# Dequantisation by smaller units, interleaved passes, and a tail in column halves, in an attention and feed-forward kernel

### Which function is being tuned?

```python
x = layernorm(x + attention(x))     # 32 heads of 16, causal, softmax, output projection Wo
x = layernorm(x + ffn(x))           # all in float32

def ffn(x):                         # M = 1792 hidden features, D = 512
    Wg, Wu, Wd = (NF4_CODE[q] * absmax_of_its_block_of_64 for each matrix)
    return (silu(x @ Wg.T) * (x @ Wu.T)) @ Wd.T

def layernorm(x): return (x - mean(x)) / sqrt(var(x) + 1e-5)
```

### Which lines change?

The units become finer at both ends: tile 0 in a quarter, a quarter and a half, the last tile in thirds (gate, up and down columns), so 21 units in place of 18. The side buffers and the buffers for scales are picked and released by tile, with columns of their own for each unit. ScalarE alternates passes of one unit with the first passes of the next. The lists `FILLS` are new, and there is no longer a call of `fill` between the late instructions of the head normalisation nor inside the token normalisations. Turned tokens go to two banks and are copied in two parts. The last normalisation takes its root from ScalarE. The down products of token tile 0 are held back by one tile, those of token tile 1 by four, the latter in two column halves.

`BENT_BY_DVE` is an empty tuple, and the code for it does nothing.

```diff
-UNITS = [(tile, n * TILE // 2, TILE // 2) for tile in range(HALVED) for n in range(2)]
-UNITS += [(tile, 0, TILE) for tile in range(HALVED, MT)]
+UNITS = [(0, 0, TILE // 4), (0, TILE // 4, TILE // 4), (0, TILE // 2, TILE // 2)]
+UNITS += [(tile, n * TILE // 2, TILE // 2) for tile in range(1, HALVED) for n in range(2)]
+UNITS += [(tile, 0, TILE) for tile in range(HALVED, MT - 1)]
+UNITS += [(MT - 1, n * D, D) for n in range(3)]
...
-HELD = 3
-HIDDEN = HELD + 2
+HELD = 1, 4
+HIDDEN = HELD[1] + 2
...
-        return [(u, *bend) for u in range(len(UNITS)) for bend in self.BENDS]
+
+        steps = [(0, "a", 0), (0, "b", 0)]
+        for u in range(len(UNITS)):
+            steps += [(u, "a", 1), (u + 1, "a", 0), (u, "a", 2), (u + 1, "b", 0), (u, "a", 3)]
+        return [(u, chain, n) for u, chain, n in steps
...
-        return self.side[:, u % SIDES, 0:UNITS[u][2]]
+        tile, start, width = UNITS[u]
+        return self.side[:, tile % SIDES, start:start + width]
...
-        if u >= LOADED:
-            sp.wait_ge(self.scaled, u - LOADED + 1)
-        sp.dma_start(self.scales[:, u % LOADED, 0:width], self.scales_in[tile, :, start:start + width]).then_inc(
-            self.scales_loaded[u % LOADED], 16)
+        if tile >= LOADED:
+            sp.wait_ge(self.scaled, last_unit(tile - LOADED, start + width) + 1)
+        sp.dma_start(self.factors(u), self.scales_in[tile, :, start:start + width]).then_inc(self.scales_loaded[u], 16)
...
         to = self.aside(u) if chain == "a" else self.place(u)
         if first:
             act.wait_ge(self.codes_loaded[u], 16)
-            if chain == "a" and u >= SIDES:
-                act.wait_ge(self.joined, u - SIDES + 1)
+            if chain == "a" and UNITS[u][0] >= SIDES:
+                tile, start, width = UNITS[u]
+                act.wait_ge(self.joined, last_unit(tile - SIDES, start + width) + 1)
...
+                act.wait_ge(self.bent["a", 0], u + 1)
...
-            act.wait_ge(self.bent, self.bends(u, chain, n - 1))
+            act.wait_ge(self.bent[chain, n - 1], u + 1)
...
 FILLS = {
     'act': [
-        19, 5, 5, 6, 4, 1, 2, 1, 8, 2, 1, 2, 5, 2, 3, 2, 5, 3, 5, 2, 3, 4, 0, 0,
+        23, 6, 6, 7, 4, 0, 2, 0, 7, 3, 0, 3, 1, 3, 7, 1, 4, 3, 3, 4, 4, 11, 1, 2,
     ],
     'dve': [
-        0, 0, 0, 0, 0, 1, 0, 0, 0, 1, 0, 0, 0, 0, 0, 0, 0, 0, 1, 2, 0, 0, 0, 3, 0, 0, 0, 3, 0, 0, 0, 0, 3, 0,
-        0, 0, 2, 1, 0, 1, 2, 0, 0, 0, 1, 0, 0, 2, 0, 1, 2, 0, 6, 3, 0, 1, 3, 4, 3, 0, 2, 5, 1, 0,
+        0, 0, 0, 0, 0, 0, 0, 0, 0, 1, 0, 0, 0, 0, 0, 0, 1, 0, 0, 2, 0, 0, 0, 4, 0, 0, 0, 3, 0, 0, 0, 0, 5, 0,
+        0, 1, 1, 1, 0, 1, 1, 1, 4, 0, 4, 0, 3, 4, 1, 0, 6, 2, 2, 1, 2, 7, 0, 5,
     ],
 }
...
-            load_wqk(0)
-            for half in range(2):
+            def load_first(half):
                 ks = slice(KT // 2 * half, KT // 2 * (half + 1))
+                sp.dma_start(wqk[:, 0, 0, ks], w_qk[0, 0, :, ks]).then_inc(first_loaded[half], 16)
                 sp.dma_start(x_in[:, ks], x_t[:, ks]).then_inc(x_loaded[half], 16)
+
+            load_first(0)
+            load_first(1)
             sp.dma_start(bqk[:], b_qk).then_inc(bqk_loaded, 16)
             load_wqk(1)
+            deq.load_codes(sp, 0)
             load_wqk(2)
-            deq.load_codes(sp, 0)
+            deq.load_codes(sp, 1)
             load_wqk(3)
...
-            for n in range(2 * QT):
+            for n in range(QT):
                 root(n)
...
             for t in range(QT):
                 fill()
-                act.wait_ge(xt_done, t + 1)
-                nc.scalar.activation(xt[:, :, t * P:(t + 1) * P], ps_x[t][:].rearrange("p (k n) -> p k n", k=KT),
-                                     ACT.Copy).then_inc(xt_copied, 1)
+                for half, bank in enumerate((ps_x[t], ps_o[t])):
+                    act.wait_ge(xt_done, 2 * t + half + 1)
+                    nc.scalar.activation(xt[:, 2 * half:2 * half + 2, t * P:(t + 1) * P],
+                                         bank[:, 0:2 * P].rearrange("p (k n) -> p k n", k=2),
+                                         ACT.Copy).then_inc(xt_copied, 1)
...
             fill()
+            for n in range(QT, 2 * QT):
+                act.wait_ge(moments_done, n + 1)
+                nc.scalar.activation(rs[:, 0, n:n + 1], moments[:, n, 1:2], ACT.Sqrt, bias=consts[:, 0:1],
+                                     scale=1.0).then_inc(root_done, 1)
...
-            def normalise_heads(f, cols=slice(0, L)):
-                first, n = cols.start == 0, f + (cols.start > 0)
-                fill()
-                if first:
-                    dve.wait_ge(pv_done, 2 * f + 2)
-                    if f >= 2:
-                        dve.wait_ge(at_done, f - 1)
+            def invert_sums(f, cols=slice(0, L)):
+                if f >= 2:
+                    dve.wait_ge(at_done, f - 1)
                 sums = ps_o[f % 2][:, L + cols.start:L + cols.stop]
                 nc.vector.reciprocal(inverses[:, f % 2, cols], sums).then_inc(inverted, 1)
-                fill()
+
+            def normalise_heads(f, cols=slice(0, L)):
+                n = f + (cols.start > 0)
                 dve.wait_ge(inverted, n + 1)
                 nc.vector.tensor_tensor(at_t[:, f, cols], ps_o[f % 2][:, cols], inverses[:, f % 2, cols],
                                         ALU.mult).then_inc(at_done, 1)

-            def measure(n):
-                dve.wait_ge(z_done, n + 1)
-                nc.vector.bn_stats(stats[:, n], y[:, n % QT]).then_inc(stats_done, 1)
-                dve.wait_ge(stats_done, n + 1)
-                nc.vector.bn_aggr(moments[:, n], stats[:, n]).then_inc(moments_done, 1)
+            def measure(n, part=0, cols=slice(0, D)):
+                nc.vector.bn_stats(stats[:, n, part], y[:, n % QT, cols]).then_inc(stats_done, 1)
+
+            def add_attention(t):
+                dve.wait_ge(bo_added, QT)
+                dve.wait_ge(o_done, t + 1)
+                nc.vector.tensor_tensor(y[:, t], ps_x[t][:], y[:, t], ALU.add).then_inc(z_done, 1)
+                dve.wait_ge(z_done, t + 1)
+                measure(t)
+                dve.wait_ge(stats_done, t + 1)
+                aggregate(t, 1)
+
+            def aggregate(n, parts):
+                nc.vector.bn_aggr(moments[:, n], stats[:, n, 0:parts]).then_inc(moments_done, 1)
+                dve.wait_ge(moments_done, n + 1)
+                nc.vector.tensor_scalar(rs[:, 2, n:n + 1], moments[:, n, 1:2], EPS, -0.5, ALU.add, ALU.mult).then_inc(newton, 1)

             def normalise(n):
-                variance, root, factor, inverse = (rs[:, k, n:n + 1] for k in range(4))
+                root, negative, factor, inverse = (rs[:, k, n:n + 1] for k in range(1, 5))
+                if n >= QT:
+                    dve.wait_ge(root_done, n - QT + 1)
+                    nc.vector.reciprocal(root, rs[:, 0, n:n + 1]).then_inc(rs_done, 1)
                 dve.wait_ge(rs_done, n + 1)
-                nc.vector.scalar_tensor_tensor(factor, root, variance, root, ALU.mult, ALU.mult).then_inc(newton, 1)
                 dve.wait_ge(newton, 3 * n + 1)
-                nc.vector.tensor_scalar(factor, factor, -0.5, 1.5, ALU.mult, ALU.add).then_inc(newton, 1)
+                nc.vector.scalar_tensor_tensor(factor, root, negative, root, ALU.mult, ALU.mult).then_inc(newton, 1)
                 dve.wait_ge(newton, 3 * n + 2)
-                nc.vector.tensor_tensor(inverse, root, factor, ALU.mult).then_inc(newton, 1)
+                nc.vector.scalar_tensor_tensor(inverse, factor, 1.5, root, ALU.add, ALU.mult).then_inc(newton, 1)
                 dve.wait_ge(newton, 3 * n + 3)
                 nc.vector.tensor_scalar(y[:, n % QT], y[:, n % QT], moments[:, n, 0:1], inverse, ALU.subtract,
                                         ALU.mult).then_inc(x1_done, 1)
...
+            fill()
+            dve.wait_ge(pv_done, 2)
+            invert_sums(0)
+            fill()
             normalise_heads(0)
             merge(3)
             for f in range(1, KT - 1):
+                fill()
+                dve.wait_ge(pv_done, 2 * f + 2)
+                invert_sums(f)
+                fill()
                 normalise_heads(f)
-            for t in range(QT):
-                normalise_heads(KT - 1, slice(t * P, (t + 1) * P))
-            for t in range(QT):
-                fill()
-                dve.wait_ge(bo_added, QT)
-                dve.wait_ge(o_done, t + 1)
-                nc.vector.tensor_tensor(y[:, t], ps_x[t][:], y[:, t], ALU.add).then_inc(z_done, 1)
-                measure(t)
-                fill()
-                normalise(t)
+            fill()
+            dve.wait_ge(pv_done, QUADS)
+            invert_sums(KT - 1, early)
+            normalise_heads(KT - 1, early)
+            invert_sums(KT - 1, late)
+            normalise_heads(KT - 1, late)
+            add_attention(0)
+            normalise(0)
+            fill()
+            add_attention(1)
+            normalise(1)
```

(165 more changed lines are left out.)

12 lines of the change are left out of this document (6 added, 6 removed).

### Where does the old version spend its time?

The page is one execution under the profiler, slowest core; times in us unless marked ns, Lnnn a source line. Parts: engine busy times, 40 slices in busy tenths (PEclk is TensorE's granted clock), DMA queues, the critical chain, the costliest instruction groups (busy, mean ns, idle before and its releaser), DMA issues.

```text
span 161.5 us, 2585 instructions; the slowest of 8 cores (159.0 to 161.5 us)
## 1 busy us (share of the span) xinstructions
PE 144.7 (90%) x1024; PEld 103.1 (64%) x1024; DVE 115.7 (72%) x152; ACT 121.6 (75%) x116; POOL 22.9 (14%) x44
## 2 busy tenths in 40 slices
PE   7999999999977999992899998999999999999910
PEld 7987787555554664331897874787667766778400
DVE  5446999978877997298731999729698378891462
ACT  3039998987996699998879999979999999800000
POOL 7300000430821333303300000000000000000020
PEclk9999999999999999998589999999999999999995
DMA  6799989999999997059190254640515600000011
GB/s 103 233 304 294 352 208 378 336 164 295 335 319 328 322 350 251 5 213 329 60 350 21 49 174 170 196 177 18 145 58 187 195 0 0 4 0 2 0 65 65
DMA packets 7787, 28.47 MB, mean 176 GB/s; under 512 B 992, under 2 KB 992, under 8 KB 7520
## 3 DMA queue, kind: packets, MB, share of 16 engines
q1 hardware_dynamic: 7776, 28.32, 55.6%
HBM read 27.79 MB, written 0.52 MB: 175 GB/s over the span
## 4 chain that ended last, share of the span: by engine, by line
PE 55%; DVE 26%; ACT 9%; issue 5%; POOL 2%; POOLq 0%; DVEq 0%; ACTq 0%
PE ps_s L647 23%; PE ps_o L654 11%; DVE red L399 9%; PE ps_s L573 6%; ACT side L125 4%; PE ps_s L533 4%; DVE w_a L138 3%; ACT pt L365 3%; PE ps_o L558 2%; PE ps_x L542 2%; PE ps_o L619 2%; PE ps_s L586 2%; DVE w_a L134 2%; DVE stack_q L417 1%; DVE side L131 1%
## 5 line engine op out<-in xcount | busy, mean ns | idle before, releaser
L125 ACT ACTIVATE side<-side 128x1536 f32<-128x1536 f32 (+1 forms) x54 | 64.5, 1194 | 0.8
L647 PE MATMUL ps_s<-xt,w_a 128*128 128x256 f32 (+1 forms) x144 | 27.6, 352 | 0.7 <-ACT xt L369 0.7
L647 PEld LDWEIGHTS ps_s<-xt,w_a 128*128 128x128 f32 x144 | 24.4, 209 | 5.3 <-issue 2.4
L520 DVE TENSOR_TENSOR hid<-ps_s,silu_g 128x256 f32<-128x256 f32 x14 | 5.9, 422 | 18.8 <-PE ps_s L647 11.5
L342 POOL TENSOR_SCALAR_AFFINE_SELECT pt<-pt 128x512 f32<-128x512 f32 x16 | 11.1, 718 | 46.5 <-ACT pt L365 46.5
L125 ACT ACTIVATE side<-w_a 128x768 f32<-128x768 int32 (+1 forms) x11 | 11.1, 1008 | 8.8 <-DMA w_a<-q_codes 8.6
L399 DVE TENSOR_REDUCE red<-ps_s 128x12 f32<-128x1536 f32 x8 | 14.0, 1756 | 3.8 <-PE ps_s L586 3.7
L365 ACT ACTIVATE pt<-ps_s 128x1536 f32<-128x1536 f32 x8 | 11.6, 1449 | 5.1 <-PE ps_s L573 5.1
L131 DVE TENSOR_SCALAR side<-side 128x1536 f32<-128x1536 f32 (+1 forms) x18 | 13.9, 773 | 1.5 <-ACT side L125 1.5
L647 PE MATMUL ps_s<-xt,w_c 128*128 128x256 f32 x64 | 14.5, 379 | 0.0
L647 PEld LDWEIGHTS ps_s<-xt,w_c 128*128 128x128 f32 x64 | 12.2, 190 | 3.4 <-issue 1.7
(11 more groups left out here) (77 smaller groups left out, 219.9 us busy)
## 6 DMA issues: line engine op xcount, KB each, us to landing
scales<-absmax SPq DMA_DIRECT2D x10, 768.0 KB, 4.4
w_a<-q_codes SPq DMA_DIRECT2D x8, 384.0 KB, 13.7
scales<-absmax SPq DMA_DIRECT2D x8, 384.0 KB, 13.6
w_c<-q_codes SPq DMA_DIRECT2D x4, 768.0 KB, 11.6
w_a<-q_codes SPq DMA_DIRECT2D x3, 768.0 KB, 19.8
w_d<-q_codes SPq DMA_DIRECT2D x3, 768.0 KB, 7.7
wqk<-w_qk SPq DMA_DIRECT2D x8, 256.0 KB, 7.9
wv<-w_t SPq DMA_DIRECT2D x1, 1024.0 KB, 13.4
```

The source lines that it names most:

```text
L125: self.nc.scalar.activation(to, of, ACT.Prelu, bias=bias, scale=scale, alpha=slope).then_inc(self.bent, 1)
L647: done = nc.tensor.matmul(gate_up_bank(j)[:, matrix, cols], slots(j)[:, start:start + P], xt[:, k, cols], start=k == 0, stop=k == KT - 1)
```

### How fast was the old version?

| | us |
|---|---|
| median of 3 runs | 163.73 (163.07, 163.73, 182.83) |
| the profiled execution | 163.32 |
| its span on the slowest core | 161.5 |
| span of the other cores | 159.0 to 161.3 |
| busy in the span: TensorE | 144.7 (90%) |
| busy: weight loads / VectorE / ScalarE / GpSimd | 103.1 / 115.7 / 121.6 / 22.9 |

### Faster or slower?

Run time went down by 3.7%.

| | before | after |
|---|---|---|
| device time, median | 163.12 us (163.07 to 163.73, 3 runs) | 157.26 us (156.75 to 157.87, 4 runs) |
| ratio | | 0.963, 95% interval 0.958 to 0.968 |
| profiled execution / its span | 163.32 / 161.5 us | 157.87 / 155.9 us |
| core spans, median of the profiled execution | 160.7 us | 154.5 us |

The account below looks back on a forecast made before the run. Limit shared: a score, maxima and exponential chain up to the first normalisation, then TensorE with ScalarE's dequantisation just in time. Gains 1.6 (3.1 less 1.5 given back) + 1.6 + 0.3 = 3.5 us: 160.2 us, range 157.6 to 162.6.

Parts of the forecast that it names:

- The clock: Whole kernel: 0.3 us of gain, for the clock and small steps together, beside the other terms.
- The weight scaling between the head inversions: Chain ahead of the feed-forward stage: this VectorE scaling leaves it, a gain of 0.95 us.
- Two banks for the turned tokens: Ahead of the feed-forward stage: half of 1.13 us of turning and part of the copy leave, about 0.8 us.
- The ScalarE pass between the last two exponentials: Chain ahead of the feed-forward stage: this pass leaves it, as its new list entry is 0; gain 1.37 us.
- Fifteen more ScalarE passes: ScalarE dequantisation: three more units of five passes cost 1.5 to 3 us; 1.5 us counted as given back.
- The last tile in thirds: Last gate product: starts before the whole scaling is over, so not all of the 3.1 us is given back.
- The tail: Kernel's end: tile 0 complete after two products, new chain ending near 157.4 instead of 159.03 us, 1.6 us gained.

### Why was the prediction right in direction and too small?

The kernel became about 6 us faster, 157.26 us; forecast were 3.5 us, 160.2 us with a range from 157.6. The main cause of the measured outcome is that no weight step (a clamp, join or scaling of dequantised weights on VectorE) stands in the late head normalisation and the token normalisations any more: with four of them put back, and all else as after, the kernel took 160.46 and 161.04 us, 3.5 us more. Up to 2.1 us of that is TensorE's clock. In that kernel with small products added ahead of the first turning, two cores ran the same instructions, one at full clock and one at half clock from 76 to 82 us, and needed 78.58 and 80.68 us from the last weighing to the last silu. Taken out of the kernel before, and nothing else changed, the same four steps gave 1.5 us, and there the clock still fell on three of four cores; the fourth, whose clock held, needed 77.9 us from the last weighing to the last silu, where the kernel before needs 80.8 us and the kernel after 75.9 us.

- **The clock was booked at 0.3 us together with small steps.** This is the step that failed: the clock measured about 1 us in the kernel before and 2.1 us where it fell in full in the new kernel with the steps put back. The page before showed the granted clock at half around 80 us, and the prediction did not ask what the gap ahead of it costs. TensorE was idle for 2.96 us before its first turning, then ran at 1.2 GHz for up to 6.7 us, and 16 products took 3.78 us in place of 2.02. After, the gap is 1.16 us, and the clock stays at 2.4 GHz. In the kernel before, small products in the gap held the clock on most cores, and the core spans fell by 1.05 us; there weight steps of ScalarE and VectorE hold up the next stage as well, so that not all of the clock's worth came.
- **The weight scaling between the head inversions was to give 0.95 us.** It gave 0.7 us, as the first addition now waits for its output product. The second thing that leaves with the steps was missed: GpSimd's root took 1.68 us beside VectorE's clamp and join, and 0.74 us without them. For the second token tile it took 1.4 and 0.74 us. From the last weighing to the first turning 1.8 us were won.
- **Two banks for the turned tokens were to give 0.8 us.** From the first turning to the first gate product the core that was read took 1.81 us before and 1.01 us after, as forecast, but partly by luck: the 1.13 us of turning that the forecast halved were at half clock. On the five cores whose clock had not yet fallen the turning took 0.66 us and the whole 1.34 us. And the saving does not reach the chain, as TensorE waits 0.45 us for VectorE ahead of the second turning.
- **The ScalarE pass between the last two exponentials was to give 1.37 us.** It gave nothing: the last weighing began at 66.1 us, and in two other kernels with the same instructions up to there at 65.4 and 65.5 us, where it had begun at 65.5 us before. Now the last exponential waits for its scores instead (2.26 us), and the four VectorE steps that now run earlier slow GpSimd's clearing of the last scores from 1.22 us to 1.94 to 2.29 us. With three of the four steps moved back the clearing took 1.2 to 1.4 us, and the weighing began at 64.85 us.
- **Fifteen more ScalarE passes were to take 1.5 us back.** They took no busy time: ScalarE is busy 121.5 us and was 121.6 us. Passes that wait for the one before them came every 0.86 us at 768 columns; alternated with those of the next unit they come every 0.74 us. By this working that saving pays for the added ones; no run has the alternation alone.
- **The last tile in thirds** was counted as the reason why not all is given back. With the last tile as one unit the stage from the second turning to the last silu took 0.75 us longer.
- **The tail was forecast at 1.6 us** and gave 1.70 us from the last silu to the last instruction, by the means named (with the old tail put back, 11.72 us in place of 10.02 us): token tile 0 is complete after two products, and tile 1 is added in halves once tile 0 is normalised.

What is not isolated: the turned tokens in two banks and the new lists of steps behind them. With the clock held in the old kernel, second turning to last silu still takes 66.08 us against 64.65 us, and its chain runs there through weight steps and not through TensorE; how the 1.4 us divide between alternated passes, side and scale buffers picked by tile, the lists and the thirds of the last tile (0.75 us in the new kernel) no run separates. The sooner loads and the quarters of tile 0 have no run of their own; the start of the last weighing shows no gain from them.

### What carries over to other kernels?

When background steps are interleaved with a serial chain of small instructions, price three things and not one: their own time, what they do to an engine that shares ports with theirs, and the gap that they open for TensorE, whose clock may fall and be paid for in the next stage (up to 2.1 us here). Look at the granted clock behind every gap of TensorE ahead of a dense stage. Dependent passes on ScalarE cost less when two units alternate (0.74 us in place of 0.86 us at 768 columns), so finer units need not cost busy time.

### What did the runs show of the hardware?

ScalarE, timeline of before and of after, at 768 columns: three passes that depend on each other, and three that follow in alternation.

```profile
12.36 2.58 ACT L125 ACTIVATE side<-side 128x768 f32<-128x768 f32 x3
```

```profile
17.58 0.84 ACT L136 ACTIVATE side<-w_a 128x768 f32<-128x768 int32 x1 [0.54 <-DMA w_a<-q_codes]
18.33 0.83 ACT L136 ACTIVATE side<-side 128x768 f32<-128x768 f32 x1
19.06 0.83 ACT L136 ACTIVATE w_a<-w_a 128x768 f32<-128x768 int32 x1
```

The dependent ones take 0.86 us each, the alternated ones start 0.73 to 0.75 us apart. For the Sqrt of the last normalisation ScalarE loads a table, 1.28 us; it did so at 143.82 us, right behind its last silu and ahead of its wait for the moments at 148.5 us, so that the load cost nothing.

The clock does not depend on the instructions and gaps alone: with gaps of 1.65 and 1.22 us around the first turning (weight steps put back, small products ahead), cores 0 and 1 kept 2.4 GHz and cores 2 and 3 fell to 1.2 GHz in the same execution. With gaps of 1.34 and 1.36 us (steps taken out of the kernel before), it fell on core 0 and held on core 7, whose gaps were 1.35 and 1.33 us.
